# One delta-rule scan step: one product and one sum for both halves of the state, both expansions behind them, and the copy of the block's result on VectorE

## The chip, the cores and the metric

The kernel runs on one core of a Trainium2 chip. The metric is device time in microseconds for the whole program, the median of several runs. The core has five engines that follow their own instruction queues and wait for each other by semaphores: TensorE (PE in the profile, with its weight loads as PEld), VectorE (DVE), ScalarE (ACT), GpSimd (POOL) and SyncE (SP), which here only starts transfers.

## The reference, cut to what matters

The program is one transformer layer over x of 8 x 1024 x 256, all in float32: a layer norm, a projection to q, k, v and beta, a recurrence over time for each of 16 heads of width 16, an output projection, and a mixture of 64 experts. The change is in the recurrence:

```python
q, k, v, beta = split(normed @ w_qkvb + b_qkvb); beta = sigmoid(beta); k = k / norm(k)
def step(S, inp):                                   # S: 16 x 16 for each of 8 * 16 heads
    q_t, k_t, v_t, beta_t = inp
    retrieval = einsum('bhij,bhj->bhi', S, k_t)
    S = S + einsum('bhi,bhj->bhij', beta_t * (v_t - retrieval), k_t)
    o_t = einsum('bhij,bhj->bhi', S, q_t)
    return S, o_t
scan over 1024 steps of time
```

## The kernel before, in words

The 8 * 16 = 128 pairs of batch and head are the 128 partitions. Time is cut into 16 windows of 64 steps, and each window into 16 blocks of 4 steps (`NWIN`, `NB`, `MB`), so the scan is a chain of 256 blocks. Within a block the four steps are solved together: with the state S as it stands at the block's start, VectorE forms v minus retrieval for the four steps, multiplies by a 4 x 4 matrix X for each row (made a window ahead from beta and the products of keys), which gives U, the four rank-one updates' left factors, and then S gains the sum over the four steps of U times key.

S lives in PSUM in two halves by its rows, `S[0]` and `S[1]`, 8 rows of 16 each. The instructions of one block on VectorE, in `window` of `scan`, h being the half, are:

- `retrieve(h)` (L966): S times the keys of the four steps, 512 elements, into `prod`; waits until TensorE has finished half h of the update of the block before (`S_ready`)
- `reduce(h)` (L978): the sum over 17 columns (16 of retrieval, one of -v that ScalarE's `put_v` has set), into `diff`; for h = 0 it waits for three semaphores
- `apply_x(h)` (L986) and `sum_x(h)` (L995): product with X and sum over four, 128 elements each, into `Up` (half of U, in PSUM, in the same bank as `diff`)
- `expand(h)` (L1000): U times key, 512 elements, into `outer`; releases TensorE's update of half h
- `free(k)`: a place for preparing the next window; only blocks 3 (`squares`, the sum of squares of the keys, at k = 2) and 4 (`normalize`, one part at each k) use it

The order in each block is written out by hand: retrieve 0, free 0, reduce 0, retrieve 1, apply 0, reduce 1, sum 0, free 1, expand 0, apply 1, sum 1, expand 1, free 2. The counters `step[h]` advance by 3 in each block (`STEPS`): retrieve, reduce and apply of half h.

TensorE adds `outer` into S by `update(n)` (L646): for each half four products with the identity, which the profile shows as eight records of each half. Its queue is in order: update, then the block's other work, which is turning outputs (L653, L676), projecting the tokens two windows ahead (L700, windows 0 to 13 only), turning x (L689) and summing products of keys for the next window (L711 in blocks 6 to 8, L720 in blocks 9 to 13, not in the last window). ScalarE copies S to SBUF for the outputs (`copy_state`, L555), copies U (`copy_u`, L504), and does smaller copies. GpSimd forms the products for the outputs: `sqp` from the copied S (L869), `uq` from the copied U (`in_block`, L851), and the next window's pairs and solve. Windows 0, 1, 14 and 15 are written out for VectorE; windows 2 to 13 are six turns of a hardware loop of two windows, in which semaphore targets are computed at run time.

Of the kernel before, what the change touches and what calls it, by code (L numbers as in the profile page):

```python
# [7 lines left out]
ALU = mybir.AluOpType  # L8
ACT = mybir.ActivationFunctionType
AX = mybir.AxisListType  # L10

B, T, D = 8, 1024, 256
NH, HD = 16, 16
NT = B * T
P = 128
# [12 lines left out]
MB = 4  # L28
# [20 lines left out]
def later(n, first):  # L49

    return not isinstance(n, int) or n >= first
# [267 lines left out]
def scan(nc, m, w, x, lanes_dram, scan_dram):  # L319

    with ExitStack() as c:
# [14 lines left out]
        HI = HD // 2  # L336
# [6 lines left out]
        STEPS = 3  # L343
# [141 lines left out]
        def _(act):  # L485
# [10 lines left out]
                act.wait_ge(ss_ready, w + 2)  # L496
                act.activation(inv[:], ss[:], ACT.Sqrt).then_inc(norm_ready, 1)

            def copy_u(n, i):

                act.wait_ge(outer_ready[1], n + 2)
                if later(n, R):
                    act.wait_ge(o_in_ready, n - R + 2)
                act.copy(U[:, i % R], Up[i % 2]).then_inc(uc_ready, 1)  # L504

            def normalize_x(c, j):

                if j == 0:
# [69 lines left out]
            def window(w, s, p, last=False, normalizes=True, turns=True, projects=True, goes_on=True):  # L578
                for i in range(NB):
                    n = w * NB + i  # L580
                    if i > 0 or later(n, 1):
                        copy_u(n - 1, (i - 1) % NB)
                    copy_state(n, i)
                    if i < NB - 1:
                        put_v(s, i + 1)
                    elif not last:
                        put_v(1 - s, 0)
                    if i == 0:
                        copy_h(w, s)
                    if i % OB == 0 and later(n, 2 * OB):  # L590
                        copy_turned(w * NO + (i // OB - 2))
                    if i % OB == 1 and later(n, 2 * OB):
                        evacuate(s, i // OB - 2, w * NO + (i // OB - 2), p)
                    if i % 2 == 0 and projects:
                        evacuate_lanes(w, i // 2)
                        if i < NB - 2 or goes_on:
                            act.wait_ge(staged, w * 8 + (i // 2 + 2))
                            set_bias((i // 2 + 1) % 2)
                    if i % 2 == 0 and 0 <= i - TURN_AT - 1 < B and turns:
                        copy_nT(w + 1, 1 - s, (i - TURN_AT - 1) // 2)  # L600
                    if 0 <= i - NORM_AT < B // 2 and s == 1 and normalizes:
                        for j in range(2):
                            normalize_x(p + 2, 2 * (i - NORM_AT) + j)
                    if i == BEGIN and not last:
                        begin(w + 1, 1 - s, p + s)
                    if i == NORMS and not last:
                        norms(w + 1)
                    if i == G_COPY and not last:
                        copy_g(w + 1, 1 - s)
# [20 lines left out]
            window(NWIN - 3, 1, NWIN // 2 - 2, normalizes=False, turns=False, goes_on=False)  # L630
            window(NWIN - 2, 0, NWIN // 2 - 1, turns=False, projects=False)
            window(NWIN - 1, 1, NWIN // 2 - 1, last=True, normalizes=False, turns=False, projects=False)
            copy_u(BLOCKS - 1, NB - 1)
            for i in range(NO - 2, NO):
                copy_turned((NWIN - 1) * NO + i)
                evacuate(1, i, (NWIN - 1) * NO + i, NWIN // 2 - 1)
# [256 lines left out]
        def _(v):  # L893
# [56 lines left out]
            def window(w, s, last=False, first=False):  # L950
                for b in range(NB):
                    n = w * NB + b
                    at = slice(b * MB, (b + 1) * MB)
                    key = kind(s, k_)[:, at, :].rearrange("p t (o j) -> p o t j", o=1).broadcast_to([P, HI, MB, HD])
                    half = [slice(h * HI, (h + 1) * HI) for h in range(2)]

                    def free(k):
                        if not last:
                            prepare(w + 1, 1 - s, b, k)

                    def retrieve(h):

                        if b == 0 and h == 0:
                            v.wait_ge(k_ready, w + 2)
                        v.wait_ge(S_ready, n * 2 + (h + 2))
                        v.tensor_tensor(prod[:, b % 2, half[h], :, 0:HD],  # L966
                                        S[h][:, 0:HI * HD].rearrange("p (i o j) -> p i o j", o=1, j=HD)
                                        .broadcast_to([P, HI, MB, HD]),
                                        key, ALU.mult).then_inc(step[h], 1)

                    def reduce(h, at):

                        v.wait_ge(step[h], at)
                        if h == 0:
                            v.wait_ge(v_ready, n + 2)
                            if later(n, 2):
                                v.wait_ge(uc_ready, n)
                        v.tensor_reduce(diff[b % 2][:, h], prod[:, b % 2, half[h]], AX.X, ALU.add, negate=True  # L978
                                        ).then_inc(step[h], 1)

                    def apply_x(h, at):

                        v.wait_ge(step[h], at)
                        if b == 0 and h == 0:
                            v.wait_ge(x_ready, w + (MB + 1))
                        v.tensor_tensor(xprod[:, h],  # L986
                                        X[:, s, b, half[h], :].rearrange("p i (a b) -> p i a b", b=MB),
                                        diff[b % 2][:, h].rearrange("p i (o b) -> p i o b", o=1)
                                        .broadcast_to([P, HI, MB, MB]),
                                        ALU.mult).then_inc(step[h], 1)  # L990

                    def sum_x(h, at):

                        v.wait_ge(step[h], at)
                        v.tensor_reduce(Up[b % 2][:, half[h], :], xprod[:, h], AX.X, ALU.add).then_inc(u_ready, 1)  # L995

                    def expand(h):

                        v.wait_ge(u_ready, n * 2 + (h + 2))
                        v.tensor_tensor(outer[:, h], Up[b % 2][:, half[h], :].rearrange("p i (t o) -> p i t o", o=1)  # L1000
                                        .broadcast_to([P, HI, MB, HD]), key, ALU.mult
                                        ).then_inc(outer_ready[h], 1)

                    at = n * STEPS
                    retrieve(0)
                    free(0)
                    reduce(0, at + 2)
                    retrieve(1)
                    if first and b == 0:
                        first_solve()  # L1010
                    apply_x(0, at + 3)
                    reduce(1, at + 2)
                    sum_x(0, at + 4)
                    free(1)
                    expand(0)
                    apply_x(1, at + 3)
                    sum_x(1, at + 4)
                    expand(1)
                    free(2)

            for a in range(MB - 1):
# [761 lines left out]
```

## Time and profile before

| | us |
|---|---|
| median of 3 runs | 2268.25 |
| lowest and highest | 2265.12, 2277.51 |
| the profiled execution, its own time | 2274.35 |
| its span, first to last instruction | 2272.6 |
| busy: PE, DVE, ACT, POOL | 1823.1, 1700.3, 850.1, 1323.7 |
| mean granted TensorE clock | 0.937 |

The span is that of the profiled execution; around it lie 1.75 us in which no instruction is seen. The busy times are sums over the whole program, in which the scan is one stage of several. In the profile a row of the timeline gives start and length in microseconds, engine, line, operation, what it writes and reads and the shape; an idle time ahead of it stands in brackets, with the instruction that ended it.

### The profile page before, as it was taken

The numbers are of one execution on the slowest core, as the hardware profiler recorded it, in microseconds if no ns is written. First come the engines' busy times: TensorE is split into PE (matmuls) and PEld (weight loads), VectorE is DVE, ScalarE is ACT, GpSimd is POOL, SyncE is SP. The second block draws the span as 40 slices with busy tenths as digits, with TensorE's granted clock in tenths as the row PEclk, the third lists the DMA queues.
The fourth block names the chain that finished last, engine by engine and source line by source line (L and its number), as shares of the span: only waits on it lengthen the run. The fifth ranks groups of instructions, "written<-read, shape, count | busy, mean of one in ns | idle before, by whom it ended". The sixth has DMA issues, their size and how long they took to land. (4 is left out here: it accounts for less than half of the span.)

```text
span 2272.6 us, 39635 instructions
## 1 busy us (share of the span) xinstructions
PE 1823.1 (80%) x11264; PEld 1439.0 (63%) x11264; DVE 1700.3 (75%) x4155; ACT 850.1 (37%) x2348; POOL 1323.7 (58%) x1082
## 2 busy tenths in 40 slices
PE   6488988988889889888888887765688886777875
PEld 3376766767767767677677676654555553566664
DVE  6699999889988988989989999973544544545542
ACT  2245454444444544544544433225033331222221
POOL 0277877868868768678777787747000000455554
PEclk9699999999999999999999999997889998898888
DMA  8212212122122122221311220007352122577773
GB/s 230 95 29 84 66 38 85 32 64 78 35 76 75 38 67 52 61 65 31 94 57 38 65 66 10 10 10 229 91 151 76 66 84 77 141 178 176 174 172 75
DMA packets 280791, 189.69 MB, mean 83 GB/s; under 512 B 177697, under 2 KB 272033, under 8 KB 278561
## 3 DMA queue, kind: packets, MB, share of 16 engines
q1 hardware_dynamic: 261040, 161.28, 24.5%
q0 software_dynamic: 12288, 18.88, 4.9%
q10 hardware_dynamic: 7280, 7.34, 1.0%
q8 instruction: 85, 1.39, 0.2%
q14 instruction: 98, 0.79, 0.1%
HBM read 116.92 MB, written 70.55 MB: 82 GB/s over the span
## 5 line engine op out<-in xcount | busy, mean ns | idle before, releaser
L646 PE MATMUL sc_S<-sc_outer,ident 128*128 128x128 f32 x4096 | 591.0, 291 | 213.0 <-DVE sc_outer L1000 178.2
L646 PEld LDWEIGHTS sc_S<-sc_outer,ident 128*128 128x128 f32 x4096 | 509.5, 196 | 359.4 <-issue 187.4
L869 POOL TENSOR_TENSOR sc_sqp<-sc_Sc,sc_lanes 128x1024 f32<-128x1024 f32 x256 | 519.6, 2029 | 142.8 <-ACT sc_Sc L555 140.1
L978 DVE TENSOR_REDUCE sc_DU<-sc_prod 128x32 f32<-128x544 f32 x512 | 370.5, 724 | 40.9 <-DVE sc_prod L966 37.1
L966 DVE TENSOR_TENSOR sc_prod<-sc_S,sc_lanes 128x512 f32<-128x512 f32 x512 | 351.0, 685 | 55.9 <-PE sc_S L646 34.0
L1000 DVE TENSOR_TENSOR sc_outer<-sc_DU,sc_lanes 128x512 f32<-128x512 f32 x512 | 352.8, 689 | 17.1
L555 ACT COPY sc_Sc<-sc_S 128x128 f32<-128x128 f32 x512 | 191.8, 387 | 392.1 <-DVE sc_prod L966 391.7
L851 POOL TENSOR_TENSOR sc_uq<-sc_U,sc_KQ 128x256 f32<-128x256 f32 x256 | 196.8, 769 | 174.6 <-ACT sc_U L504 174.6
L653 PE MATMUL sc_OT<-ident,sc_sqp 128*128 128x128 f32 x2048 | 271.7, 277 | 0.0
L653 PEld LDWEIGHTS sc_OT<-ident,sc_sqp 128*128 128x128 f32 x2048 | 238.8, 144 | 0.0
L700 PE MATMUL sc_pj<-pj_W,pj_nT 128*128 128x512 f32 x448 | 237.6, 613 | 0.7 <-ACT sc_pj L525 0.7
L504 ACT COPY sc_U<-sc_DU 128x64 f32<-128x64 f32 x256 | 54.1, 212 | 305.2 <-DVE sc_outer L1000 303.8
L1578 POOL MEMSET ex_zero<- 128x1 f32 x1 | 0.1, 98 | 286.6 <-POOLq L57 286.6
L995 DVE TENSOR_REDUCE sc_DU<-sc_xprod 128x32 f32<-128x128 f32 x512 | 147.8, 289 | 8.8
L1616 PE MATMUL ex_gu<-ex_xT,wgu 128*96 128x128 f32 x1024 | 148.4, 306 | 1.1 <-ACT ex_xT L1662 0.5
L986 DVE TENSOR_TENSOR sc_xprod<-sc_X,sc_DU 128x128 f32<-128x128 f32 x512 | 141.6, 277 | 4.5 <-POOL sc_X L842 4.4
L1616 PEld LDWEIGHTS ex_gu<-ex_xT,wgu 128*96 128x96 f32 x1024 | 134.4, 186 | 6.9 <-issue 1.8
L1555 POOL DMA_INDIRECT out_dram<-ex_yw,ex_tok_cur x64 | 102.2, 1597 | 39.6 <-issue 39.0
L720 PEld LDWEIGHTS sc_GH<-sc_hprod,ident 128*128 128x128 f32 x512 | 77.3, 190 | 34.0 <-issue 34.0
L793 POOL TENSOR_TENSOR sc_hprod<-sc_lanes 128x1024 f32<-128x1024 f32 (+1 forms) x64 | 98.4, 1552 | 0.0
L1092 PE MATMUL ao_ps<-ao_w_out_sb,ao_oT 128*128 128x256 f32 x256 | 63.6, 410 | 33.1 <-DMA ao_oT<-scan_dram 32.4
L1603 PE MATMUL ex_tp<-ident,ex_xg 128*128 128x128 f32 x128 | 29.7, 318 | 72.5 <-DMA ex_xg<-rows_dram,ex_tok_cur 72.5
(188 smaller groups left out, 2839.0 us busy)
## 6 DMA issues: line engine op xcount, KB each, us to landing
sc_lanes<-lanes_dram SPq DMA_DIRECT2D x16, 2048.0 KB, 8.2
lanes_dram<-sc_stage SPq DMA_DIRECT2D x112, 256.0 KB, 4.1
wgu<-in_L_ffn_w_gate_dram SPq DMA_DIRECT2D x64, 192.0 KB, 3.1
wgu<-in_L_ffn_w_up_dram SPq DMA_DIRECT2D x64, 192.0 KB, 3.6
wd<-in_L_ffn_w_down_dram SPq DMA_DIRECT2D x64, 192.0 KB, 3.8
rows_dram<-rt_rows SPq DMA_DIRECT2D x16, 640.0 KB, 3.3
scan_dram<-sc_ow SPq DMA_DIRECT2D x16, 512.0 KB, 4.2
x_again<-in_L_attn_x_dram SPq DMA_DIRECT2D x8, 1024.0 KB, 11.9
```

Source lines behind the costliest of these rows:

```text
L555: act.copy(Sc[:, i % RS, :, h * HI:(h + 1) * HI].rearrange("p j i -> p i j"), S[h][:, 0:HI * HD].rearrange("p (i j) -> p i j", j=HD)).then ...
L646: last = pe.matmul(S[h][:, 0:HI * HD].rearrange("p (i j) -> p i j", j=HD), m["ident"][:], outer[:, h, :, t, :], start=False, stop=t == MB ...
L653: return pe.matmul(OT[:, 0:P], piece.rearrange("p r t -> p (r t)"), m["ident"][:], start=start, stop=stop, is_transpose=True)
L700: last = pe.matmul(pj[:], nT[:, u, k, 2 * g:2 * g + 2, :].rearrange("p b t -> p (b t)"), by_head(W[:, k], half), start=False, stop=k == 1, ...
L851: pool.tensor_tensor(uq[:, g, :, r].rearrange("p s (t i) -> p s t i", i=HD), U[:, b % R].rearrange("p i (s o) -> p s o i", o=1) .broadcast ...
L869: pool.tensor_tensor(sqp[:, g, :, r].rearrange("p j (t i) -> p j t i", i=HD), Sc[:, b % RS].rearrange("p j (o i) -> p j o i", o=1) .broadc ...
L966: v.tensor_tensor(prod[:, b % 2, half[h], :, 0:HD], S[h][:, 0:HI * HD].rearrange("p (i o j) -> p i o j", o=1, j=HD) .broadcast_to([P, HI, ...
L978: v.tensor_reduce(diff[b % 2][:, h], prod[:, b % 2, half[h]], AX.X, ALU.add, negate=True).then_inc(step[h], 1)
L986: v.tensor_tensor(xprod[:, h], X[:, s, b, half[h], :].rearrange("p i (a b) -> p i a b", b=MB), diff[b % 2][:, h].rearrange("p i (o b) -> p ...
L995: v.tensor_reduce(Up[b % 2][:, half[h], :], xprod[:, h], AX.X, ALU.add).then_inc(u_ready, 1)
L1000: v.tensor_tensor(outer[:, h], Up[b % 2][:, half[h], :].rearrange("p i (t o) -> p i t o", o=1) .broadcast_to([P, HI, MB, HD]), key, ALU.mu ...
L1616: last = pe.matmul(gu[d][0:FH, g * 2 + f, :], WGU[:, r, g, k, f * FH:(f + 1) * FH], xT[:, d, k, :], start=k == 0, stop=k == KC - 1)
```

## The change

The two small products and sums of a block become one each, over all 16 rows, so both `reduce` come ahead of them and both `expand` behind them. The copy of U moves from ScalarE to VectorE, behind the second expansion, and an empty instruction keeps the counter of half 1 at three steps a block. The new order is: retrieve 0, free 0, retrieve 1, reduce 0, reduce 1, free 1, apply both, sum both, expand 0, expand 1, copy U, empty instruction, free 2.

```diff
--- before
+++ after
@@ scalar engine @@
-            def copy_u(n, i):
-                act.wait_ge(outer_ready[1], n + 2)
-                if later(n, R):
-                    act.wait_ge(o_in_ready, n - R + 2)
-                act.copy(U[:, i % R], Up[i % 2]).then_inc(uc_ready, 1)
...
-                    if i > 0 or later(n, 1):
-                        copy_u(n - 1, (i - 1) % NB)
@@ vector engine, one block @@
-                    def reduce(h, at):
-                        v.wait_ge(step[h], at)
+                    def reduce(h):
+                        v.wait_ge(step[h], n * STEPS + 2)
...
-                    def apply_x(h, at):
-                        v.wait_ge(step[h], at)
-                        if b == 0 and h == 0:
+                    def apply_x():
+                        for h in range(2):
+                            v.wait_ge(step[h], n * STEPS + 3)
+                        if b == 0:
                             v.wait_ge(x_ready, w + (MB + 1))
-                        v.tensor_tensor(xprod[:, h],
-                                        X[:, s, b, half[h], :].rearrange("p i (a b) -> p i a b", b=MB),
-                                        diff[b % 2][:, h].rearrange("p i (o b) -> p i o b", o=1)
-                                        .broadcast_to([P, HI, MB, MB]),
-                                        ALU.mult).then_inc(step[h], 1)
-                    def sum_x(h, at):
-                        v.wait_ge(step[h], at)
-                        v.tensor_reduce(Up[b % 2][:, half[h], :], xprod[:, h], AX.X, ALU.add).then_inc(u_ready, 1)
+                        v.tensor_tensor(xprod[:].rearrange("p h i a b -> p (h i) a b"),
+                                        X[:, s, b].rearrange("p i (a b) -> p i a b", b=MB),
+                                        diff[b % 2].rearrange("p h i (o b) -> p (h i) o b", o=1)
+                                        .broadcast_to([P, HD, MB, MB]),
+                                        ALU.mult).then_inc(step[0], 1)
+                    def sum_x():
+                        v.wait_ge(step[0], n * STEPS + 4)
+                        v.tensor_reduce(Up[b % 2], xprod[:].rearrange("p h i a b -> p (h i) a b"), AX.X, ALU.add
+                                        ).then_inc(u_ready, 2)
                     def expand(h):
-                        v.wait_ge(u_ready, n * 2 + (h + 2))
+                        v.wait_ge(u_ready, n * 2 + 3)
...
+                    def copy_u():
+                        if later(n, R):
+                            v.wait_ge(o_in_ready, n - R + 2)
+                        v.tensor_copy(U[:, b % R], Up[b % 2]).then_inc(uc_ready, 1)
...
                     retrieve(0)
                     free(0)
-                    reduce(0, at + 2)
                     retrieve(1)
...
-                    apply_x(0, at + 3)
-                    reduce(1, at + 2)
-                    sum_x(0, at + 4)
+                    reduce(0)
+                    reduce(1)
                     free(1)
+                    apply_x()
+                    sum_x()
                     expand(0)
-                    apply_x(1, at + 3)
-                    sum_x(1, at + 4)
                     expand(1)
+                    copy_u()
+                    v.nop().then_inc(step[1], 1)
                     free(2)
```

## Rows read from the trace of the kernel before

**Rows 1.** Busy time of PE, PEld, DVE, ACT, POOL; granted clock, DMA share, GB/s.

```profile
600.00:800.00 200.00, 175.52 (x1204) 144.20 (x1204) 178.73 (x362) 93.09 (x269) 156.88 (x116) 0.98 0.21 57
```

**Rows 2.** Groups by line and shape: busy us, mean ns, idle before and releaser.

```profile
L646 PE MATMUL sc_S<-sc_outer,ident 128*128 128x128 f32 x4096 | 591.0, 291 | 213.0 <-DVE sc_outer L1000 178.2 <-ACT sc_Sc L555 17.4
...
L978 DVE TENSOR_REDUCE sc_DU<-sc_prod 128x32 f32<-128x544 f32 x512 | 370.5, 724 | 40.9 <-DVE sc_prod L966 37.1 <-ACT sc_prod L560 0.8
...
L966 DVE TENSOR_TENSOR sc_prod<-sc_S,sc_lanes 128x512 f32<-128x512 f32 x512 | 351.0, 685 | 55.9 <-PE sc_S L646 34.0 <-issue 12.6
...
L995 DVE TENSOR_REDUCE sc_DU<-sc_xprod 128x32 f32<-128x128 f32 x512 | 147.8, 289 | 8.8
L986 DVE TENSOR_TENSOR sc_xprod<-sc_X,sc_DU 128x128 f32<-128x128 f32 x512 | 141.6, 277 | 4.5 <-POOL sc_X L842 4.4
...
L504 ACT COPY sc_U<-sc_DU 128x64 f32<-128x64 f32 x256 | 54.1, 212 | 305.2 <-DVE sc_outer L1000 303.8 <-issue 0.9
```

**Rows 3.** Timeline of VectorE, one quiet block and the start of the next.

```profile
804.05 0.69 DVE L966 TENSOR_TENSOR sc_prod<-sc_S,sc_lanes 128x512 f32<-128x512 f32 x1
804.93 0.73 DVE L978 TENSOR_REDUCE sc_DU<-sc_prod 128x32 f32<-128x544 f32 x1 [0.19 <-DVE sc_prod L966]
805.57 0.68 DVE L966 TENSOR_TENSOR sc_prod<-sc_S,sc_lanes 128x512 f32<-128x512 f32 x1
806.17 0.28 DVE L986 TENSOR_TENSOR sc_xprod<-sc_X,sc_DU 128x128 f32<-128x128 f32 x1
...
806.99 0.28 DVE L995 TENSOR_REDUCE sc_DU<-sc_xprod 128x32 f32<-128x128 f32 x1
807.31 0.69 DVE L1000 TENSOR_TENSOR sc_outer<-sc_DU,sc_lanes 128x512 f32<-128x512 f32 x1
...
808.56 0.69 DVE L1000 TENSOR_TENSOR sc_outer<-sc_DU,sc_lanes 128x512 f32<-128x512 f32 x1
809.33 0.69 DVE L966 TENSOR_TENSOR sc_prod<-sc_S,sc_lanes 128x512 f32<-128x512 f32 x1
```

**Rows 4.** Timeline of TensorE and VectorE: updates, and a retrieve that waited.

```profile
808.13 2.40 PE L646 MATMUL sc_S<-sc_outer,ident 128*128 128x128 f32 x16
...
867.55 1.98 PE L646 MATMUL sc_S<-sc_outer,ident 128*128 128x128 f32 x16
...
868.67 0.69 DVE L966 TENSOR_TENSOR sc_prod<-sc_S,sc_lanes 128x512 f32<-128x512 f32 x1 [0.56 <-PE sc_S L646]
...
873.66 2.05 PE L646 MATMUL sc_S<-sc_outer,ident 128*128 128x128 f32 x16 [0.75 <-ACT sc_Sc L555]
```

**Rows 5.** Timeline of both engines, first block behind a loop's return.

```profile
820.19 0.69 DVE L1000 TENSOR_TENSOR sc_outer<-sc_DU,sc_lanes 128x512 f32<-128x512 f32 x1
...
821.01 3.78 PE L646 MATMUL sc_S<-sc_outer,ident 128*128 128x128 f32 x16 [3.25 <-DVE sc_outer L1000]
...
823.12 0.69 DVE L966 TENSOR_TENSOR sc_prod<-sc_S,sc_lanes 128x512 f32<-128x512 f32 x1 [0.99 <-PE sc_S L646]
...
824.83 0.69 DVE L966 TENSOR_TENSOR sc_prod<-sc_S,sc_lanes 128x512 f32<-128x512 f32 x1
```

**Rows 6.** Busy time and granted clock, columns as in rows 1, around rows 5.

```profile
820.00:824.00 4.00, 2.99 (x14) 3.00 (x15) 2.72 (x6) 1.56 (x6) 2.47 (x2) 0.55 0.33 135
```

**Rows 7.** Timeline of TensorE: updates behind idle times of several lengths.

```profile
215.49 3.32 PE L646 MATMUL sc_S<-sc_outer,ident 128*128 128x128 f32 x16 [2.38 <-DVE sc_outer L1000]
...
844.89 2.39 PE L646 MATMUL sc_S<-sc_outer,ident 128*128 128x128 f32 x16 [2.15 <-DVE sc_outer L1000]
...
1445.41 3.49 PE L646 MATMUL sc_S<-sc_outer,ident 128*128 128x128 f32 x16 [2.75 <-DVE sc_outer L1000]
...
1486.72 2.41 PE L646 MATMUL sc_S<-sc_outer,ident 128*128 128x128 f32 x16 [1.54 <-DVE sc_outer L1000]
```

**Rows 8.** Timeline of VectorE: the sum of squares in block 3.

```profile
839.42 1.21 DVE L896 TENSOR_REDUCE sc_ss<-sc_sq 128x64 f32<-128x1024 f32 x1
```

**Rows 9.** Line L966 as a whole: durations, first and last start.

```profile
L966 DVE TENSOR_TENSOR sc_prod<-sc_S,sc_lanes x512: 674/682/694, 80.0 to 1519.5; 128x512 f32<-128x512 f32 x171
```

More of the change, by code:

```diff
@@ L632, in _ @@
             window(NWIN - 1, 1, NWIN // 2 - 1, last=True, normalizes=False, turns=False, projects=False)
-            copy_u(BLOCKS - 1, NB - 1)
             for i in range(NO - 2, NO):
@@ L1002, in expand @@
                                         ).then_inc(outer_ready[h], 1)
-                    at = n * STEPS
+                    def copy_u():
+                        if later(n, R):
+                            v.wait_ge(o_in_ready, n - R + 2)
+                        v.tensor_copy(U[:, b % R], Up[b % 2]).then_inc(uc_ready, 1)
                     retrieve(0)
                     free(0)
-                    reduce(0, at + 2)
                     retrieve(1)
```

## The prediction

> **What bounds the kernel now.** I read the table of engine time by stage first, because the edit touches one stage only. In the scan VectorE works about 179 of 200 us and TensorE 176, at a granted clock of 0.98 [rows 1]. Two engines that full, with a recurrence between them, do not tell which one sets the pace, so the next view is the timeline of one block. A quiet block takes 5.28 us from one start of `retrieve(0)` to the next, 804.05 to 809.33 [rows 3]. VectorE stands there only for 0.19 us in front of `reduce(0)`, and a few hundredths elsewhere. It is the pace maker, and TensorE's part of the recurrence fits under its work. How it fits is the point. `expand(0)` ends at 808.00 (807.31 plus 0.69) and TensorE begins the state update 0.13 us later, at 808.13 [rows 3, 4]. While it adds the first half into S, VectorE does the second half's product, sum and expansion. While it adds the second half, VectorE does the next block's `retrieve(0)` and `reduce(0)`. The list of groups says how well that works: in 512 `retrieve` instructions VectorE waited 34 us for S, most of it in few blocks [rows 2].
>
> Call E the end of `expand(0)`. Before, the next `retrieve(0)` stands 1.33 us behind E (809.33 minus 808.00) and the next `retrieve(1)` 2.85 us behind it (1.33, then 805.57 minus 804.05 = 1.52 for the pair) [rows 3]. TensorE's deliveries are to be compared with these two numbers.
>
> **What TensorE needs.** In the quiet block the 16 records of an update take 2.40 us, but they pause in the middle for the second `expand`. Where TensorE came late and both halves were ready, the 16 ran without pause in 1.98 us from 867.55, and `retrieve(0)`, which had been waiting, started at 868.67, 1.12 us behind the first record [rows 4]. So half one is usable at E + 0.13 + 1.12 = E + 1.25. For half two I take the modelled end of the last record plus 0.04. The one block I found where VectorE waits for it supports that: at half clock the update began at 821.01, lasted 3.78 us, ended at 824.79, and `retrieve(1)` started at 824.83 [rows 5]. At full clock this gives E + 0.13 + 1.98 + 0.04 = E + 2.15. With the 2.05 us of another unpaused update [rows 4] it is E + 2.22. I use E + 2.20.
>
> **The change, part by part.** *Removed:* four small instructions of a block, two products (277 ns) and two sums (289 ns), together 1.13 us [rows 2]. *Added in their place:* one product and one sum over 256 elements. The trace has none. They lie between the half-size instruction and twice it, 0.28 to 0.56 us for each; by the slope from 128 to 512 elements (277 to 685 ns) a product of 256 is 0.41, and by the slope from 128 to 544 (289 to 724 ns) a sum is 0.42 us. I take these, since slope and fixed part come from the same engine and similar operands. *Copy of the result:* ScalarE's 212 ns [rows 2] goes from that engine, which is not the limit, to VectorE. The same slope from 277 ns at 128 elements gives 0.21 us at 64; bounds 0.1 to the 0.28 of a 128-element product. I take 0.2, of which 0.12 is seen from start to start, as neighbours overlap by 0.08. The empty instruction behind it has no row: between nothing and 0.2 us, I take 0.06. ScalarE's lighter queue and the earlier start of GpSimd's `uq` product move nothing that VectorE or TensorE waits for in a quiet block, so I cost them at nothing; a late Sc copy costs the 0.75 us seen ahead of one update [rows 4], in few blocks, and that can only get rarer.
>
> *Moved:* `retrieve(1)` now stands directly behind `retrieve(0)`, ahead of `reduce(0)`; both expansions stand at the end of the block. This is the costly part. Behind E there is now `expand(1)` (0.61 from start to start), the copy (0.12), the empty instruction (0.06), then `retrieve(0)`, then `retrieve(1)`. VectorE reaches `retrieve(0)` at E + 0.7 to 0.9, but half one is there at E + 1.25. It reaches `retrieve(1)` at E + 1.25 + 0.60 = E + 1.85, but half two is there at E + 2.20. The copy and the empty instruction are hidden by the first wait, with some 0.4 us to spare; without that cover they would cost 0.18 us in each of 256 blocks. Queued behind the waiting `retrieve(1)` is the whole rest of the block, `reduce(0)` too, though its own input is ready.
>
> From `retrieve(1)` to the next E, start to start as the rows show overlaps and gaps [rows 3]: `retrieve(1)` 0.60, `reduce(0)` 0.63 (its 0.19 gap goes, as its input is old), `reduce(1)` 0.72 + 0.03, product 0.41 + 0.03, sum 0.42 + 0.04, `expand(0)` 0.69: 3.57 us. A block takes 2.20 + 3.57 = 5.77 us, with bounds 5.70 (half two at 2.15 and the product and sum each 0.01 lower) and 5.90 (half two at 2.22 and half a tenth of a microsecond more in front of it, each of the two 0.03 higher).
>
> *TensorE's other work* between two updates has 5.77 - 2.05 = 3.7 us of room; in a quiet block it is done in 5.28 - 2.40 = 2.9 at most, as the update starts at once. It stays hidden, and TensorE is idle for longer. In 24 light blocks of the last two windows (8 and 16, with no projection and no pair sums) it now stands 1.54 us ahead of an update [rows 7]. It would stand 1.54, plus the block's 0.73 (5.77 less 5.04), plus the pause of 0.42, which moves ahead of the update: 2.7 us. What follows such an idle time is in rows 7: an update behind 2.15 us was as fast as ever (2.39 with its pause), those behind 2.38 and 2.75 took 3.32 and 3.49, and that behind 3.25 took 3.78 at a granted clock of 0.55, a mixture of 2.4 and mostly 1.2 GHz [rows 5, 6]. So many light blocks should fall to the lower level. An update then ends some 1.5 us later (3.32 to 3.78 us against 1.98), and VectorE, waiting for its second half, loses all of it. A slow update and slow work behind it also fill TensorE, so that the next block should find it busy and fast again. I take half of the 24: 12 times 1.5, +18, with bounds of nothing and all, +36.
>
> **The sum.** The 512 `retrieve` rows run from 80.0 to 1519.5 us, 5.64 us a block [rows 9]. Sorting all 255 starts by their distance:
> 39 blocks of 5.05 us (loops written out, where the 0.19 gap is 0.03) gain 0.72 each: +28.
> 120 blocks of 5.27: 0.50 each, +60.
> 40 blocks of 5.64, where TensorE came late: they have more room now and become 5.77, +5.
> 49 blocks of 6.35. In about 30 of them VectorE does 0.2 to 1.2 us of work for the next window behind its second expansion, such as the 1.21 us sum of squares [rows 8]; that now covers the wait, and these gain what the merged operations save, about 0.2 each, -6. In about 14 TensorE's other work is the limit: nothing. In 5, behind a loop's return, TensorE runs at half clock, as in rows 5: `retrieve(1)` waits for half two already, but the 3.57 us behind it replace the 2.43 of before (805.57 to 808.00 in rows 3), +6.
> 7 long ones (first solve, loop returns) are unchanged, as the return itself hides the update.
> Together +93 us, and the 18 of the light blocks: +111. On the profiled execution's own 2274.35 us this is 2385; that execution is 0.27% above the median of the runs, so on the median 2268.25 it is **2379 us**, 4.9% slower. The bounds 5.70 and 5.90 over 200 blocks give -14 and +26.
>
> The Trainium skill has both sides of this trade in "Perfetto Trace Analysis", section "Optimizing Scalar/DVE Operations": larger operations help where the engine is saturated, smaller ones where it makes another engine wait. By the first alone the sum would be the first rival's time below; by the second, mine. The 2.40 against 1.98 us of rows 4 show which holds: TensorE was fed in halves.
>
> **Rivals.** *VectorE's work alone counts (faster).* If both halves of S came before VectorE asks, a block would be 0.60 + 0.60 + 0.63 + 0.75 + 0.44 + 0.46, the two expansions at 0.61, 0.12 and 0.06: 4.88 us: 0.39 less in 120 blocks, 0.17 in 39, about 0.2 in 90, some -70 us, 2198. It decides if half two is usable 1.4 us behind E. Rows 4 and 5 put it at 2.15 or later. Chance 0.06.
>
> *Half of the wait is made up (no change).* With half two at E + 1.75, blocks are 5.32, and 0.05 and 0.27 lost in 159 blocks meet 0.2 to 0.3 gained in some 80: 2265. It would need the update to run unpaused in 1.6 us; the shortest rows are near 1.98. Chance 0.05.
>
> *The clock holds, or falls widely.* If light blocks stay at full clock, 2361. If all 24 fall, and the 15 blocks with the sum of squares too (idle 2.15 ahead of the update now, 2.15 + 0.42 - 0.2 = 2.37 then, next to the 2.38 that fell [rows 7]), at 1.2 us each since that sum already covers a part, it is 2361 + 36 + 18 = 2415. "TensorE: Matmul & The Clock Gate" of the Trainium skill, Part 1, says that waits between bursts can throttle the array again and again; rows 7 agree for the longer gaps. Chance 0.25 for the first and 0.15 for the second.
>
> My forecast holds the remaining 0.49, between 2365 and 2400 by itself. The **range** is 2340 to 2415: it takes in both cases of the clock and, at the low end, a wait for half two that is 0.1 us shorter than taken. A measurement of this kernel cannot tell 0.5% from nothing. Faster 0.06, same 0.05, slower 0.89.
>
> **What would show it.** Right: blocks near 5.77 us; `retrieve(0)` idle about 0.4 and `retrieve(1)` about 0.35 us, both released by TensorE's update; updates of 16 records in about 2.0 us without a pause; product and sum near 0.41 and 0.42; TensorE's idle time ahead of an update grown by about half a microsecond, ScalarE's copies of U gone to VectorE; in the last two windows some updates of 3.3 us and more, behind idle times of 2.4 us and more. Wrong: `retrieve(1)` starting without a wait (then half two comes earlier than I read it), merged operations at twice the small ones, or slow updates in most blocks of the scan, where the clock would be the story.

## The result: 8% slower, and the profile after

| | before | after |
|---|---|---|
| median, us | 2272.69 | 2458.91 |
| lowest to highest of 4 runs | 2265.12 to 2277.51 | 2449.8 to 2464.3 |
| span of the profiled execution | 2272.6 | 2457.3 |

The ratio is 1.0813 (95% interval 1.0783 to 1.0843): 186 us more, where 111 were forecast. The way was right, the size was not, and the time lies outside the range. One of the four runs of the kernel with four small instructions below was in a slow state, 2529.75 us at a granted clock of 0.735, and is left out of its time and ratio. Line numbers have moved: `retrieve` is now L956, `reduce` L968, the merged product L977, the merged sum L986, `expand` L992, the copy of U L1000, and TensorE's update L636.

The groups of the changed kernel by line and shape answer to [rows 2]:

```profile
L636 PE MATMUL sc_S<-sc_outer,ident 128*128 128x128 f32 x4096 | 591.7, 304 | 372.1 <-DVE sc_outer L992 346.0 <-issue 17.1 <-ACT sc_Sc L548 8.9
...
L956 DVE TENSOR_TENSOR sc_prod<-sc_S,sc_lanes 128x512 f32<-128x512 f32 x512 | 352.6, 690 | 246.6 <-PE sc_S L636 244.3 <-issue 2.1
L968 DVE TENSOR_REDUCE sc_DU<-sc_prod 128x32 f32<-128x544 f32 x512 | 344.1, 718 | 0.0
...
L986 DVE TENSOR_REDUCE sc_DU<-sc_xprod 128x64 f32<-128x256 f32 x256 | 109.4, 427 | 28.2
L977 DVE TENSOR_TENSOR sc_xprod<-sc_X,sc_DU 128x256 f32<-128x256 f32 x256 | 106.9, 417 | 26.4 <-DVE sc_DU L968 2.8
...
L1000 DVE COPY sc_U<-sc_DU 128x64 f32<-128x64 f32 x256 | 54.6, 213 | 0.0
```

VectorE's wait for S has grown from 34 to 244 us, and TensorE's wait for `outer` from 178 to 346: each engine waits for the other in turn. The merged product and sum take 417 and 427 ns, as the slopes said. But each of these two groups has about 27 us of idle time ahead of it, over 256 instructions 0.1 us each; the small ones before had 4.5 and 8.8 us over 512.

The timeline of both engines shows a quiet block, 805.81 to 811.76, to be held against [rows 3, 4] (x2 is two instructions shown as one row):

```profile
804.62 2.05 PE L636 MATMUL sc_S<-sc_outer,ident 128*128 128x128 f32 x16 [1.20 <-DVE sc_outer L992]
...
805.81 0.69 DVE L956 TENSOR_TENSOR sc_prod<-sc_S,sc_lanes 128x512 f32<-128x512 f32 x1 [0.61 <-PE sc_S L636]
...
806.70 0.69 DVE L956 TENSOR_TENSOR sc_prod<-sc_S,sc_lanes 128x512 f32<-128x512 f32 x1 [0.20 <-PE sc_S L636]
...
807.31 1.34 DVE L968 TENSOR_REDUCE sc_DU<-sc_prod 128x32 f32<-128x544 f32 x2
...
808.76 0.42 DVE L977 TENSOR_TENSOR sc_xprod<-sc_X,sc_DU 128x256 f32<-128x256 f32 x1
...
809.29 0.43 DVE L986 TENSOR_REDUCE sc_DU<-sc_xprod 128x64 f32<-128x256 f32 x1
...
809.75 1.29 DVE L992 TENSOR_TENSOR sc_outer<-sc_DU,sc_lanes 128x512 f32<-128x512 f32 x2
...
810.57 2.05 PE L636 MATMUL sc_S<-sc_outer,ident 128*128 128x128 f32 x16 [1.96 <-DVE sc_outer L992]
...
811.76 0.69 DVE L956 TENSOR_TENSOR sc_prod<-sc_S,sc_lanes 128x512 f32<-128x512 f32 x1 [0.59 <-PE sc_S L636]
812.66 0.69 DVE L956 TENSOR_TENSOR sc_prod<-sc_S,sc_lanes 128x512 f32<-128x512 f32 x1 [0.20 <-PE sc_S L636]
```

The update runs without a pause, 2.05 us. Both retrieves wait for it: the first starts 1.19 us behind the update's first record, the second 2.08 us behind it. The block takes 5.95 us, against 5.28 before.

The other part is the clock. The timeline of TensorE shows updates of the changed kernel, with the idle time ahead of them, as in [rows 7]:

```profile
791.62 2.05 PE L636 MATMUL sc_S<-sc_outer,ident 128*128 128x128 f32 x16 [1.85 <-DVE sc_outer L992]
...
890.27 3.43 PE L636 MATMUL sc_S<-sc_outer,ident 128*128 128x128 f32 x16 [1.85 <-DVE sc_outer L992]
...
1600.94 3.53 PE L636 MATMUL sc_S<-sc_outer,ident 128*128 128x128 f32 x16 [2.61 <-DVE sc_outer L992]
...
1608.30 2.05 PE L636 MATMUL sc_S<-sc_outer,ident 128*128 128x128 f32 x16 [2.63 <-DVE sc_outer L992]
...
1614.18 3.68 PE L636 MATMUL sc_S<-sc_outer,ident 128*128 128x128 f32 x16 [2.74 <-DVE sc_outer L992]
```

Of 255 updates (the last, for which no block waits, is left out) 50 last over 2.3 us: 17 in the last two windows, where long and short updates mostly alternate, and 33 in windows 0 to 13. Of these 33, 17 stand behind idle times of 1.85 to 2.04 us, ten behind 2.40 or 2.41 (the update of block 4, behind the sum of squares), and six behind 2.63 us or more, five of these at the start or behind loop returns. Before, 12 were longer than their usual 2.40 us by more than 0.2. The stretch of the last two windows, by busy time of PE, PEld, DVE, ACT and POOL, then granted clock, ran at 0.84 of full speed (first line); before, it ran at 0.98 (second line):

```profile
1480.00:1700.00 220.00, 144.90 (x947) 136.84 (x946) 163.74 (x301) 43.83 (x146) 120.93 (x88) 0.84 0.06 17
...
1345.00:1525.00 180.00, 131.57 (x990) 117.36 (x991) 169.93 (x345) 52.57 (x186) 126.76 (x93) 0.98 0.07 21
```

Over the whole scan, 255 distances from one block's start to the next average 6.35 us against 5.64 before; the difference times 255 is 180 us, nearly all of the span's 185.

### The profile page after: what moved, and what is told of

Same layout as the page of the kernel before. It is cut to its first block and busy times, and to the rows that moved or that the text cites. A ratio compares the mean times of both kernels' runs of the same rounds, so it can differ in the third digit from the quotient of the medians.

```text
span 2457.3 us, 39551 instructions
## 1 busy us (share of the span) xinstructions
PE 1850.6 (75%) x11264; PEld 1491.0 (61%) x11264; DVE 1697.4 (69%) x3899; ACT 807.5 (33%) x2092; POOL 1321.8 (54%) x1082
## 5 line engine op out<-in xcount | busy, mean ns | idle before, releaser
L636 PE MATMUL sc_S<-sc_outer,ident 128*128 128x128 f32 x4096 | 591.7, 304 | 372.1 <-DVE sc_outer L992 346.0
L636 PEld LDWEIGHTS sc_S<-sc_outer,ident 128*128 128x128 f32 x4096 | 540.2, 213 | 495.0 <-issue 281.3
L956 DVE TENSOR_TENSOR sc_prod<-sc_S,sc_lanes 128x512 f32<-128x512 f32 x512 | 352.6, 690 | 246.6 <-PE sc_S L636 244.3
L968 DVE TENSOR_REDUCE sc_DU<-sc_prod 128x32 f32<-128x544 f32 x512 | 344.1, 718 | 0.0
L992 DVE TENSOR_TENSOR sc_outer<-sc_DU,sc_lanes 128x512 f32<-128x512 f32 x512 | 329.5, 685 | 8.8
L643 PE MATMUL sc_OT<-ident,sc_sqp 128*128 128x128 f32 x2048 | 281.1, 283 | 0.0
L643 PEld LDWEIGHTS sc_OT<-ident,sc_sqp 128*128 128x128 f32 x2048 | 249.4, 149 | 0.0
L986 DVE TENSOR_REDUCE sc_DU<-sc_xprod 128x64 f32<-128x256 f32 x256 | 109.4, 427 | 28.2
L977 DVE TENSOR_TENSOR sc_xprod<-sc_X,sc_DU 128x256 f32<-128x256 f32 x256 | 106.9, 417 | 26.4 <-DVE sc_DU L968 2.8
L526 ACT COPY sc_stage<-sc_pj 128x512 f32<-128x512 f32 x112 | 65.8, 588 | 89.5 <-PE sc_pj L690 89.5
L1303 PE MATMUL rt_gu<-rt_shared_dn,rt_act_in 96*128 96x256 f32 x256 | 73.8, 452 | 20.9 <-DVE rt_act_in L1442 20.9
```

The source lines that it names most:

```text
L636: last = pe.matmul(S[h][:, 0:HI * HD].rearrange("p (i j) -> p i j", j=HD), m["ident"][:], outer[:, h, :, t, :], start=False, stop=t == MB ...
L643: return pe.matmul(OT[:, 0:P], piece.rearrange("p r t -> p (r t)"), m["ident"][:], start=start, stop=stop, is_transpose=True)
L956: v.tensor_tensor(prod[:, b % 2, half[h], :, 0:HD], S[h][:, 0:HI * HD].rearrange("p (i o j) -> p i o j", o=1, j=HD) .broadcast_to([P, HI, ...
L986: v.tensor_reduce(Up[b % 2], xprod[:].rearrange("p h i a b -> p (h i) a b"), AX.X, ALU.add).then_inc(u_ready, 2)
```

## The experiments

All ratios are to the kernel before, timed on the same chip. The changed kernel's is 1.0813.

**The clock: TensorE kept busy.** Eight to eighteen products of a zero tile are added to the output sum in the blocks where TensorE stood idle for 1.8 us and more: blocks 0 to 5 and 15 of every window, and all blocks of the last two.

```diff
+                    for _ in range(idle):
+                        pe.matmul(OT[:, 0:P], zero[:], m["ident"][:], start=False, stop=False, is_transpose=True)
...
+            def filler(b, last, projects):
+                if last:
+                    return 18
+                return (10 if b in (0, 1, 2, 3, 4, 5, 15) else 0) + (0 if projects else 8)
```

> The changed kernel, with 10 to 18 extra products of a zero tile (they add zero to the output sum) in the blocks whose trace shows TensorE idle for 1.8 us and more ahead of an update; the result is unchanged. Theory: some 60 us of the scan are blocks whose update ran at the lower clock behind such idle time (50 updates above 2.3 us against 12 before). If TensorE is kept busy, nearly all updates take 2.05 us and the time falls by 45 to 60 us, to about 2400. Rival: the slow updates are a symptom that VectorE's own longer chain covers, or the extra products delay updates; then 2440 or more.

Measured 2411.31 us, ratio 1.0608 (1.0581 to 1.0635): 47 us less. Updates above 2.3 us fell from 50 to 9. The last two windows ran at the full clock:

```profile
1480.00:1650.00 170.00, 145.94 (x1251) 139.29 (x1250) 143.39 (x264) 40.42 (x124) 104.61 (x77) 1.00 0.03 7
```

About half of the 47 us came from the last two windows, 184 us from their first retrieve to the last where the change took 209; windows 0 to 13 took 1386 us, against 1410. More work on TensorE made the kernel faster, so the long updates were a cause and not a symptom. Quiet blocks stayed at 5.96 us: the larger part of the loss is elsewhere.

**The copy back on ScalarE.** The rest as in the change.

```diff
-                    copy_u()                 # VectorE, behind expand(1)
+                        copy_u(n - 1, (i - 1) % NB)    # ScalarE, as before
```

> The changed kernel with the copy of U back on ScalarE, everything else as changed. Theory: the copy stands in the wait for half one of the state (0.5 us and more are left behind it), so taking it away changes nothing: 2457, within 12 us. Rival: the copy is part of VectorE's chain, 0.12 to 0.2 us in each of 256 blocks; then 2410 to 2425.

Measured 2475.69 us, ratio 1.0884 (1.0834 to 1.0935), not faster. Quiet blocks take 5.96 us with or without the copy, so it is hidden there, as forecast. The time is about 15 us above the changed kernel's and not explained by the copy. Some 12 of them stand in the first blocks behind five loop returns, together 50.1 us against 37.9: there VectorE pauses with nothing that the profile shows to wait for. Long updates number 55. In the list of waits (total us, times, longest):

```profile
DVE sc_DU L978 <- issue: 16.2, 5, 3.8
```

**The changed order, with four small instructions.** The two products and two sums of before, halves in turn, at the place of the merged pair. Each waits for one semaphore and raises one by 1, as before, and the empty instruction goes; the lines shown are those of the order.

```diff
-                    apply_x()
-                    sum_x()
+                    apply_x(0)
+                    apply_x(1)
+                    sum_x(0)
+                    sum_x(1)
```

> The changed kernel's order, but two products and two sums of 128 elements in place of one of each, the halves taken in turn, so that no instruction needs the one just in front of it; expand(0) needs the first sum only. Theory: the merged pair is itself slower in the chain, as each of its two steps waits out the one before it (0.83 from the second reduce to the product, 0.53 and 0.46 behind it); independent neighbours follow each other every 0.2 us, so the tail of a block shrinks by 0.3 to 0.4 us and the time by 75 to 100 us, to about 2370. Rival (the pricing of the forecast by durations): four instructions cost 1.13 us against 0.85, so this is 0.3 us a block slower, 2530.

Measured 2344.05 us, ratio 1.0312 (1.0283 to 1.0341): 114 us less than with the merged pair, with 256 times two instructions more. Not all of it comes from the number of instructions, as the edit takes away the second wait and the step of 2 too; what these cost is measured below. The timeline of VectorE, one block and the next retrieve:

```profile
812.22 0.69 DVE L956 TENSOR_TENSOR sc_prod<-sc_S,sc_lanes 128x512 f32<-128x512 f32 x1 [0.20 <-PE sc_S L636]
812.83 1.34 DVE L968 TENSOR_REDUCE sc_DU<-sc_prod 128x32 f32<-128x544 f32 x2
814.08 0.47 DVE L976 TENSOR_TENSOR sc_xprod<-sc_X,sc_DU 128x128 f32<-128x128 f32 x2
814.48 0.48 DVE L985 TENSOR_REDUCE sc_DU<-sc_xprod 128x32 f32<-128x128 f32 x2
814.86 1.28 DVE L990 TENSOR_TENSOR sc_outer<-sc_DU,sc_lanes 128x512 f32<-128x512 f32 x2
...
816.87 0.69 DVE L956 TENSOR_TENSOR sc_prod<-sc_S,sc_lanes 128x512 f32<-128x512 f32 x1 [0.59 <-PE sc_S L636]
```

Two products take 0.47 us and two sums 0.48, as neighbours that do not need each other overlap. The first product starts under the second reduce (1.25 us behind the pair's start, against 1.45 in the change), the first expansion under the second sum. From `retrieve(1)` to the end of `expand(0)` it is 814.86 + 0.69 - 812.22 = 3.33 us, against 3.74 in the change. Quiet blocks take 5.54 us.

**reduce(0) back between the retrieves.**

```diff
                     retrieve(0)
                     free(0)
+                    reduce(0)
                     retrieve(1)
-                    reduce(0)
                     reduce(1)
```

> The changed kernel with reduce(0) back between the two retrieves, everything else as changed. Theory: VectorE no longer waits for half two of the state, but the time comes back as the gap ahead of reduce(0) and a longer chain ahead of the second reduce; blocks of the loop stay near 5.97, those written out fall from 5.88 to 5.73, and blocks with a slow update gain some; 2425 to 2450. Rival: the wait for half two is what the change costs; then a block gains its 0.2 to 0.35 us and the time falls by 50 to 90, to 2370 to 2405.

Measured 2462.03 us, ratio 1.0820 (1.0786 to 1.0853): no change, where 2425 to 2450 was expected. VectorE's quiet block shows why; the second retrieve (858.89) no longer waits, but the gap ahead of the first reduce is back and the block takes 6.07 us, 0.1 more than expected (blocks written out take 5.85, where 5.73 was expected):

```profile
857.38 0.69 DVE L956 TENSOR_TENSOR sc_prod<-sc_S,sc_lanes 128x512 f32<-128x512 f32 x1 [0.59 <-PE sc_S L636]
858.26 0.73 DVE L968 TENSOR_REDUCE sc_DU<-sc_prod 128x32 f32<-128x544 f32 x1 [0.19 <-DVE sc_prod L956]
858.89 0.68 DVE L956 TENSOR_TENSOR sc_prod<-sc_S,sc_lanes 128x512 f32<-128x512 f32 x1
859.61 0.73 DVE L968 TENSOR_REDUCE sc_DU<-sc_prod 128x32 f32<-128x544 f32 x1
```

So the wait for half two by itself is not the price; the whole chain from one expansion to the next is.

**The copy alone, in the kernel before.**

```diff
                     expand(1)
+                    copy_u()                 # on VectorE, gone from ScalarE
                     free(2)
```

> The kernel before with one part of the change alone: the copy of U on VectorE behind expand(1), off ScalarE. Theory: before, VectorE reaches the next retrieve(0) just when half one of the state is there, so here nothing hides the copy: 0.12 to 0.2 us in some 160 quiet blocks, 20 to 30 us, about 2296. Rival: the copy is hidden here too, or pays by the load it takes from ScalarE; 2271 or less.

Measured 2298.06 us, ratio 1.0102 (1.0065 to 1.0138). The total is as expected, the place is not. Quiet blocks of the loop stay at 5.28 us, those written out go from 5.04 to 5.08, and blocks 3 and 4 become 0.13 us longer, 4 us in all. The larger part is in the first block behind each of five loop returns, 9.46 to 10.27 us where it was 6.12 to 6.19: besides the pause at the return, VectorE pauses a second time, with nothing that the profile shows to wait for. The first row is the block's first retrieve, the last its second:

```profile
824.86 0.69 DVE L956 TENSOR_TENSOR sc_prod<-sc_S,sc_lanes 128x512 f32<-128x512 f32 x1 [2.27 <-issue]
825.74 0.73 DVE L968 TENSOR_REDUCE sc_DU<-sc_prod 128x32 f32<-128x544 f32 x1 [0.19 <-DVE sc_prod L956]
829.76 0.69 DVE L956 TENSOR_TENSOR sc_prod<-sc_S,sc_lanes 128x512 f32<-128x512 f32 x1 [3.29 <-issue]
```

What makes this second pause stays open. It comes in several of the kernels here, wanders between blocks 15, 0 and 1, and blurs comparisons by some 15 us.

**The waits in another order, in the kernel before.**

```diff
-                        v.wait_ge(step[h], at)
                         if h == 0:
                             v.wait_ge(v_ready, n + 2)
                             if later(n, 2):
                                 v.wait_ge(uc_ready, n)
+                        v.wait_ge(step[h], at)
```

> The kernel before with the three waits ahead of reduce(0) in another order: the two that have long been fulfilled first, the one for retrieve(0) last. Theory: in the loop's blocks the 0.19 us gap ahead of reduce(0) is the handling of the two later waits, whose targets are computed at run time, behind the one that blocks; with the blocking one last the gap is 0.03 as in the blocks written out, and some 120 to 150 blocks gain 0.15: about 2250, faster than both kernels. Rival: TensorE's half two, or the wait for half one, takes the gap over; 2265 to 2275.

Measured 2257.48 us, ratio 0.9922 (0.9903 to 0.9942): faster than both kernels. The reduce starts 0.73 us behind its retrieve, not 0.88:

```profile
853.99 0.69 DVE L966 TENSOR_TENSOR sc_prod<-sc_S,sc_lanes 128x512 f32<-128x512 f32 x1 [0.27 <-PE sc_S L646]
854.72 0.73 DVE L978 TENSOR_REDUCE sc_DU<-sc_prod 128x32 f32<-128x544 f32 x1
```

Quiet blocks of the loop fall from 5.28 to 5.12 us. Blocks where TensorE is late (7, 9 and 12) do not gain. In the blocks written out, where the targets of the waits are constants, the same order does harm: the reduce starts 0.83 us behind its retrieve, where it was 0.73, and quiet blocks take 5.15 us instead of 5.04. Such a block of this run:

```profile
1442.16 0.69 DVE L966 TENSOR_TENSOR sc_prod<-sc_S,sc_lanes 128x512 f32<-128x512 f32 x1
1442.99 0.73 DVE L978 TENSOR_REDUCE sc_DU<-sc_prod 128x32 f32<-128x544 f32 x1
```

Why another order helps there stays open.

**Less signalling in the merged pair.** In the changed kernel, the product waits for one semaphore and the sum steps its own by 1.

```diff
-                        for h in range(2):
-                            v.wait_ge(step[h], n * STEPS + 3)
+                        v.wait_ge(step[1], n * STEPS + 3)
...
-                                        ).then_inc(u_ready, 2)
+                                        ).then_inc(u_ready, 1)
...
-                        v.wait_ge(u_ready, n * 2 + 3)
+                        v.wait_ge(u_ready, n + 2)
```

> The changed kernel with less signalling in the merged pair: the product waits for the second reduce alone (the first is ahead of it in the same queue), and the sum raises its semaphore by 1 and not by 2. Theory: the gaps of 0.11 us ahead of the product and ahead of the sum, against 0.03 between dependent small instructions before, are this signalling; then a block falls from 5.95 to about 5.79, which is the forecast's 5.77, and the time by 30 to 40 us, to about 2420. Rival: the gaps belong to the larger instructions themselves; then no change, 2457.

Measured 2412.62 us, ratio 1.0608 (1.0579 to 1.0638): 46 us less. VectorE's block:

```profile
851.07 0.69 DVE L956 TENSOR_TENSOR sc_prod<-sc_S,sc_lanes 128x512 f32<-128x512 f32 x1 [0.20 <-PE sc_S L636]
851.68 1.35 DVE L968 TENSOR_REDUCE sc_DU<-sc_prod 128x32 f32<-128x544 f32 x2
853.06 0.42 DVE L976 TENSOR_TENSOR sc_xprod<-sc_X,sc_DU 128x256 f32<-128x256 f32 x1
853.51 0.43 DVE L985 TENSOR_REDUCE sc_DU<-sc_xprod 128x64 f32<-128x256 f32 x1
853.98 1.29 DVE L991 TENSOR_TENSOR sc_outer<-sc_DU,sc_lanes 128x512 f32<-128x512 f32 x2
```

Both gaps are down to 0.03 us, `retrieve(1)` to the end of `expand(0)` is 3.60 us (853.98 + 0.69 - 851.07), and quiet blocks take 5.81 us: within 0.04 of the forecast's 3.57 and 5.77. This run also has fewer long updates, 36 against 50, which are part of its 46 us.

**Both together.**

> The kernel of the run with one wait, and TensorE kept busy by the extra products of zeros as in the first experiment. If both terms are what the forecast missed and they add, 2457 - 47 - 35 = 2375, which is near the forecast. If the gaps belong to the larger instructions, 2411.

Measured 2377.71 us, ratio 1.0455 (1.0429 to 1.0481). The two terms add only in part: 81 us are gone, where 47 and 46 make 93, as the 46 hold some long updates. With TensorE kept busy the signalling alone is worth 35 us (ratio 1.0608 to 1.0455). With the gaps and most long updates gone (7 above 2.3 us), the change costs 103 us; the forecast with the clock held was 93.

**Each half of the signalling edit.** The step of 1 alone, with the product still behind two waits:

> The changed kernel where the sum raises its semaphore by 1 and not by 2, and the product still waits for both reduces. The two edits together gave 45 us. Theory: the gap ahead of the product (0.11 us) goes with its two waits and the gap ahead of the sum with something else; if the step of 2 is that, half comes back here: blocks of 5.88, about 2435. Rival: the step of 2 costs nothing and all comes from the second wait; then 2457 and gaps as in the changed kernel.

Measured 2443.14 us, ratio 1.0767 (1.0717 to 1.0816). Then the single wait alone, with the sum's step of 2:

> The changed kernel where the product waits for the second reduce alone, and the sum still raises its semaphore by 2: the other half of the pair of edits. If each of the two has its own gap, 2435 here too and blocks of 5.88; if the second wait is all, 2412 and blocks of 5.81.

Measured 2452.78 us, ratio 1.0801 (1.0757 to 1.0846). In the timelines each edit removes one gap and leaves the other, 0.11 us each. First the sum and its neighbours with a step of 1, then the product and the sum with a single wait:

```profile
859.04 0.42 DVE L977 TENSOR_TENSOR sc_xprod<-sc_X,sc_DU 128x256 f32<-128x256 f32 x1
859.50 0.43 DVE L986 TENSOR_REDUCE sc_DU<-sc_xprod 128x64 f32<-128x256 f32 x1
```

```profile
855.69 0.42 DVE L976 TENSOR_TENSOR sc_xprod<-sc_X,sc_DU 128x256 f32<-128x256 f32 x1
856.23 0.43 DVE L985 TENSOR_REDUCE sc_DU<-sc_xprod 128x64 f32<-128x256 f32 x1
```

Sum behind product is 0.46 in the first (0.53 in the change) and 0.54 in the second. Quiet blocks are 5.88 and 5.89 us, half way, as expected; the totals lie higher than half way, with 40 and 41 long updates and the pauses behind loop returns in them. The first edit also changes the number for which the expansions wait. But in the blocks written out, where that number is a constant, the gap is the same and goes too. So that the gap falls to the step of 2 is shown; why it costs that is not.

**The changed order with four small instructions, and TensorE kept busy.**

> The run with four small products and sums in the changed order, with TensorE kept busy by the extra products of zeros. It leaves of the change only the order (both expansions behind everything) and the copy. Theory: its quiet blocks stay at 5.54, against 5.28 before, and the slow updates go: 2348 less 20 to 30, about 2322, still slower than 2272, so the order alone costs 2%. Rival: most of what is left over in that run was the clock; 2290 or less.

Measured 2335.64 us, ratio 1.0277 (1.0238 to 1.0315). Seven long updates are left of 30, quiet blocks stay at 5.54 us. So the order and the copy cost 2.8% with the clock all but held, 63 us, and the clock was only 8 us of what was left in the run without the zeros, where 20 to 30 were expected. Some 20 of the 63 us stand in the first blocks behind five loop returns, 9.99 to 10.38 us where 6.12 to 6.19 were, with the pause whose cause is open. In one of them it is ahead of the first reduce:

```profile
845.67 1.35 DVE L978 TENSOR_REDUCE sc_DU<-sc_prod 128x32 f32<-128x544 f32 x2 [4.04 <-issue]
```

## Why the prediction was wrong in its size, step by step

**Right: what bounds the kernel, and the mechanism.** The halves of the state no longer take turns on the two engines. Update in one piece: forecast 2.0, measured 2.05 us. TensorE's start behind E: 0.13 as forecast (809.75 + 0.69 = 810.44, then 810.57). `retrieve(0)` 1.32 us behind E and `retrieve(1)` 2.22 (812.66 - 810.44), against 1.25 and 2.20. The waits ahead of the two are 0.59 and 0.20 us, where about 0.4 and 0.35 were forecast; their sum is near. Product 0.417 and sum 0.427, against 0.41 and 0.42. The copy is hidden in quiet blocks. TensorE's idle time in the light blocks of the last two windows was forecast at 2.7 us; where the update was long it is mostly 2.6 to 2.75.

**Wrong: the tail, "`reduce(1)` 0.72 + 0.03, product 0.41 + 0.03", sized 3.57 us.** It measured 3.74. The 0.03 came from small instructions with one wait each [rows 3]. The merged product waits for two semaphores, the merged sum steps one by 2, and ahead of each the gap is 0.11. Removing both brought the tail to 3.60 us and 46 us back, long updates included; 35 with TensorE kept busy. The price of a row was carried over to an instruction with other signals. The diff showed both, and [rows 3] had a hint: the 0.19 us ahead of `reduce(0)`, an instruction with three waits, which I took as given. The experiment on the waits shows that it too was signalling, as their order alone removes it.

**Wrong: the clock's term, "12 times 1.5, +18".** It cost about 47 us. In the last two windows long and short updates alternated much as forecast: 17 long ones at the 1.5 us taken make some 25, and keeping TensorE busy gave 25 back there. The larger miss lies in windows 0 to 13, where I took none: 33 long updates, and 24 us that came back with TensorE kept busy. Of these updates 17 stand behind idle times of 1.85 to 2.04 us, which [rows 7] had made look safe by one row at 2.15. Two updates behind the same 1.85 us took 2.05 and 3.43. An idle time ahead of one update does not decide alone, so a bound read from single rows was no bound. The trace of before already held two rows that say so, an update of 3.33 us behind 1.78 and one of 2.41 behind 2.54:

```profile
116.04 3.33 PE L646 MATMUL sc_S<-sc_outer,ident 128*128 128x128 f32 x16 [1.78 <-DVE sc_outer L1000]
...
128.79 2.41 PE L646 MATMUL sc_S<-sc_outer,ident 128*128 128x128 f32 x16 [2.54 <-DVE sc_outer L1000]
```

By the ratios, the 111 us become the measured 185 so: the blocks without the gaps and with the clock held cost 103 and not 93, the signalling 35 and not nothing, the clock 47 and not 18. The first 10 come in part from quiet blocks of 5.81 us, where 5.77 was forecast; what else is in them stays open.

**The rivals.** The faster one asked for half two 1.4 us behind E; it came at 2.22. The one without change failed for the same reason. Of the two clock cases "falls widely", at 2415 and 0.15, was the nearer, and still too low without the gaps. Its blocks with the sum of squares fell much as it said: it put the idle time there at 2.37 us; in windows 0 to 13 it was 2.40 or 2.41 thirteen times, and ten of these updates were long, two of them in windows where they had been long before.

The Trainium skill's "Perfetto Trace Analysis", section "Optimizing Scalar/DVE Operations", weighed in the prediction, says that breaking up instructions may let work finish sooner where VectorE is not saturated but makes another engine wait. The trace agrees: in the changed kernel VectorE worked 162 of the 200 us from 600 to 800, TensorE waited 346 us for `outer` in all, and four small instructions beat two larger ones at the same place. With one wait and a step of 1 on both sides the difference is 67 us (1.0608 to 1.0312), and 40 with TensorE kept busy too (1.0455 to 1.0277).

The Trainium skill's "VectorE: DVE Perf Modes", "Rules for kernel authors", says of chained operations: "Don't try to fuse for perf — DRAIN happens regardless. Minimize op *count*, not sems". On its second sentence the measurement here says the contrary on both sides: fewer signals at the same count gave 46 us, and more operations without a dependence between neighbours gave those 67. The measurement decides for chains as short as these.

## What to carry to other kernels

A chain that two engines share is priced from one release to the next: merging two halves on one engine takes away the turn in which the other worked, and the saved instruction time does not come back. Count the waits and steps of a new instruction as you count its elements, try its waits in another order, and take the gap from a row with the same signals. Where a change lengthens TensorE's idle times, look through all updates of the trace and not a few rows, and take the clock as a cost in every block with nearly such an idle time, not only in those beyond the longest that was seen to do no harm.

## What the runs showed of the hardware

On VectorE a second wait ahead of an instruction that needs its predecessor cost 0.07 us (26.4 us of idle time over 256 products is a gap of 0.10, against 0.03 with one wait), and a semaphore step of 2 cost 0.08 (28.2 us over 256 sums, 0.11, against 0.03). Two waits with run-time targets behind the blocking one cost 0.15 (0.19 against 0.04); with constant targets it was the order with the blocking wait last that cost 0.1 (0.83 against 0.73 from start to start). Small instructions that do not need each other start 0.20 us apart (two of 128 elements in 0.47 us), dependent ones 0.31, as in the kernel before:

```profile
807.92 0.28 DVE L986 TENSOR_TENSOR sc_xprod<-sc_X,sc_DU 128x128 f32<-128x128 f32 x1
808.23 0.29 DVE L995 TENSOR_REDUCE sc_DU<-sc_xprod 128x32 f32<-128x128 f32 x1
```

TensorE given idle work of zeros ran its real work faster: 47 us of 2459, at a granted clock of 1.00 against 0.84 in the last two windows.
